# Setting constant and cleared tile rows, and loading positions, one stage earlier in a kernel of two decoder layers

### What does this kernel compute?

```python
def attention(x, wq, wk, wv, wo, bo):              # layer 0: causal
    q = (x @ wq).reshape(b, t, HEADS, HEAD_DIM)     # k, v likewise
    scores = jnp.einsum('bqhd,bkhd->bhqk', q, k)
    scores = jnp.where(mask, -jnp.inf, scores)
    attn = jax.nn.softmax(scores / np.sqrt(HEAD_DIM), axis=-1)
    ctx = jnp.einsum('bhqk,bkhd->bqhd', attn, v).reshape(b, t, EMB)
    return ctx @ wo + bo

def _L1_attn_ref(w, Wq, Wk, Wv, Wr, u_bias, v_bias):   # layer 1: relative positions
    rp = (r @ Wr.T).reshape(2 * Lq - 1, H, d_head).transpose(1, 0, 2)
    AC = jnp.einsum('bhid,bhjd->bhij', q + u_bias[None, :, None, :], k)
    BD = _rel_shift(jnp.einsum('bhid,hjd->bhij', q + v_bias[None, :, None, :], rp))
    attn = jax.nn.softmax((AC + BD) * scale, axis=-1)
    out = jnp.einsum('bhij,bhjd->bhid', attn, v)
    return out.transpose(0, 2, 1, 3).reshape(B, Lq, D)
```

### What does the change do?

- The tiles c_qk, r_qu, r_k, r_qv, r_r and r_ident are allocated around the projection in front and the attention, and handed to both.
- The rows of -1 of c_qk are set by GpSimd in the first projection, as f32 words that hold two bf16 of -1, and no longer by VectorE in causal attention, where the loads now wait for nothing.
- r_qu and r_k are cleared by GpSimd, r_r and r_qv by VectorE, in the second projection; there SyncE loads the identity, and the positions once r_r is cleared, ahead of its loop.
- Relative attention starts with its loads of queries, keys and values, and TensorE with the transposes.

```diff
 def phase_project(..., positions=None, causal_qk=None, relative=None):
     @block.sync
+            if relative is not None:
+                sp.dma_start(rel_ident[:, :], ident_in).then_inc(rel_loaded, 16)
+                sp.wait_ge(rel_cleared, 1)
+                for s in range(2):
+                    sp.dma_start(rel_r[P // 2 * s:P // 2 * s + SK, :, :, :],
+                                 rel_r_in.rearrange("r (o g h) t -> g r o h t", g=2, h=G)[s]).then_inc(rel_loaded, 16)
             with sp.Fori(0, NB // 2) as it:
...
+            if relative is not None:
+                sp.wait_ge(rel_loaded, 48)
     @block.gpsimd
             pool.sem_inc(pool_slots, 2)
+            if causal_qk is not None or relative is not None:
+                pool.wait_ge(ones_set, n_set)
+            if causal_qk is not None:
+                for half in range(2):
+                    rows = causal_qk[P // 2 * half + P // 4:P // 2 * half + P // 2, :, 1, :, :]
+                    pool.memset(rows.rearrange("r s p t -> r s (p t)").bitcast(F32), MINUS_ONES)\
+                        .then_inc(rows_set, 1)
+                    pool.wait_ge(rows_set, half + 1)
+            if relative is not None:
+                for i, tile in enumerate((qu_tile, k_tile)):
+                    pool.memset(tile[:, :, :, :].rearrange("p s h t -> p (s h t)").bitcast(F32), 0.0)\
+                        .then_inc(rows_set, 1)
+                    pool.wait_ge(rows_set, i + 1)
     @block.vector
+            if relative is not None:
+                for tile in (rel_r, qv_tile):
+                    last = dve.memset(tile[:, :, :, :].rearrange("p s h t -> p (s h t)").bitcast(F32), 0.0)
+                    if tile is rel_r:
+                        last.then_inc(rel_cleared, 1)

 def phase_causal
     @block.tensor
-            pe.wait_ge(preset, 5)
+            pe.wait_ge(preset, 3)
     @block.gpsimd
             zero = pool.to_reg(0.0)
-            pool.wait_ge(preset, 2)
             for s in range(FIRST):
                 load(pool, s, s)
     @block.vector
-            for half in range(2):
-                dve.memset(qk[ROWS * half + 32:ROWS * half + ROWS, :, 1, :, :].rearrange("r s p t -> r s (p t)"), -1.0)\
-                    .then_inc(preset, 1)
             dve.memset(zeros[:, :].bitcast(F32), 0.0).then_inc(preset, 1)
...
-            dve.wait_ge(preset, 5)
+            dve.wait_ge(preset, 3)

 def phase_relative
     @block.sync
-            sp.wait_ge(pad_set, 1)
             load_queries(0, 0)
             load_queries(0, 1)
-            sp.wait_ge(pad_set, 2)
-            sp.dma_start(ident[:, :], ident_in).then_inc(consts, 16)
-            for s in range(2):
-                sp.dma_start(r[ROWS * s:ROWS * s + SK, :, :, :],
-                             r_stack.rearrange("r (o g h) t -> g r o h t", g=2, h=G)[s]).then_inc(r_loaded, 16)
-            sp.wait_ge(pad_set, 4)
             load(0, 0)
     @block.tensor
-            pe.wait_ge(consts, 16)
-
             for ps in (ps_out, *ps_wide):
                 for j in range(NT):
                     last = pe.transpose(ps[:, j * P:(j + 1) * P], ident[:, :], ident[:, :])
-            pe.wait_ge(pad_set, 4)
-            pe.wait_ge(r_loaded, 32)
             for n in range(2):
                 pe.wait_ge(qv_loaded[n], 16)
     @block.vector
-            for stack in (qv, r, qu, k):
-                dve.memset(stack[:, :, :, :].rearrange("p s h t -> p (s h t)").bitcast(F32), 0.0)\
-                    .then_inc(pad_set, 1)
```

More of the change, by code:

```diff
@@ L1 @@
+import struct
 from contextlib import ExitStack
@@ L33 @@
 BIG = -1e30
+MINUS_ONES = struct.unpack("<f", b"\x80\xbf" * 2)[0]
 Q = 32
+CAUSAL_SLOTS = 8
 TG = G * NT
@@ L446, in phase_project @@
 def phase_project(nc, sems, z_in, scale, shift, w_in, biases, tables, ident_in, stacks_out, v9_out, name,
-                  positions=None):
+                  positions=None, causal_qk=None, relative=None):
     NC = len(w_in) - 1
@@ L493, in phase_project @@
             r_stored = sem("r_stored")
+        if relative is not None:
+            qu_tile, k_tile, qv_tile, rel_r, rel_ident, rel_r_in = relative
+            rel_cleared = sem("rel_cleared")
+            rel_loaded = sem("rel_loaded")
         consts = sem("consts")
+        rows_set = sem("rows_set")
         z_loaded = [sem("z_loaded0"), sem("z_loaded1")]
@@ L667, in _, with phase_causal @@
                             .then_inc(part3_ready, 1)
-def phase_causal(nc, sems, qk_stacks, v9_in, mask_in, ident_in, ctx_out):
+def phase_causal(nc, sems, qk, qk_stacks, v9_in, mask_in, ident_in, ctx_out):
     SCALE = DH ** -0.5
@@ L684, in phase_causal @@
     BANKS = 3
-    SLOTS = 8
+    SLOTS = CAUSAL_SLOTS
     AHEAD = 3
@@ L704, in bank @@
             return ctx.enter_context(nc.psum_tensor("c_" + name, shape, F32))
-        qk = sb("qk", [P, SLOTS, 2, 2, L], BF16)
         v9 = sb("v9", [P, SLOTS, NT, G * VW])
@@ L1821, in _, with phase_relative @@
             steps(step, dve)
-def phase_relative(nc, sems, qu_stacks, qv_stacks, k_stacks, v9_in, r_stack, ident_in, skew_dram, ctx_out):
+def phase_relative(nc, sems, tiles, qu_stacks, qv_stacks, k_stacks, v9_in, skew_dram, ctx_out):
     SCALE = DH ** -0.5
@@ L1848, in bank @@
             return ctx.enter_context(nc.psum_tensor("r_" + name, [P, 512], F32))
[L1850 to L1853, removed]
+        qu, k, qv, r, ident = tiles
         v9 = sb("v9", [P, 2, NT, G * VW])
-        ident = sb("ident", [P, P])
         wide = sb("wide", [P, 2, 2, CW])
@@ L1864, in phase_relative @@
         ps_out = bank("ps_out")
-        consts = sem("consts")
-        pad_set = sem("pad_set")
         loaded = [sem("loaded0"), sem("loaded1")]
@@ L1870, in phase_relative @@
         qv_loaded = [sem("qv_loaded0"), sem("qv_loaded1")]
-        r_loaded = sem("r_loaded")
         wide_ps = sem("wide_ps")
@@ L1979, in _ @@
                     sp.wait_ge(skewed[s][c], 16 * (NI // 2))
-            sp.wait_ge(r_loaded, 32)
             sp.wait_ge(stored, 64 * (NI + 1))
@@ L2176, in program @@
     phase_attention(nc, sems, x, w_qkvT, w_fcT, b_fc, gamma, beta, ident, x1, z1)
[L2177 to L2181, removed]
+    with nc.sbuf_tensor("c_qk", [P, CAUSAL_SLOTS, 2, 2, L], BF16) as qk:
+        sems = Semaphores(nc, sems)
+        phase_project(nc, sems, z1, ln1_scale, ln1_shift, [wq, wk, wv], [None, None], [TERMS_Q, TERMS_K], ident,
+                      stacks[0:2], v9[0], "b", (rel_wrT, positions, r_stack), causal_qk=qk)
+        sems = Semaphores(nc, sems)
+        phase_causal(nc, sems, qk, qk_stacks, v9[0], mask, ident, sums[0])
     sems = Semaphores(nc, sems)
@@ L2185, in program @@
     phase_experts(nc, sems, z2, base, ln2_scale, ln2_shift, gate_w, w1, w2, w3, iota, ident, weights, x2)
[L2186 to L2190, removed]
+    with ExitStack() as ctx:
+        qu, k = (ctx.enter_context(nc.sbuf_tensor(name, [P, 2, G, L], BF16)) for name in ("r_qu", "r_k"))
+        qv = ctx.enter_context(nc.sbuf_tensor("r_qv", [P, 2, G, L + 2], BF16))
+        r = ctx.enter_context(nc.sbuf_tensor("r_r", [P, NG // 2, G, 2 * L], BF16))
+        r_ident = ctx.enter_context(nc.sbuf_tensor("r_ident", [P, P], F32))
+        sems = Semaphores(nc, sems)
+        phase_project(nc, sems, x2, None, None, [rel_wqT, rel_wqT, rel_wkT, rel_wvT], [u_bias, v_bias, None],
+                      [TERMS_Q, TERMS_Q, TERMS_K], ident, stacks[2:5], v9[1], "d",
+                      relative=(qu, k, qv, r, r_ident, r_stack))
+        sems = Semaphores(nc, sems)
+        phase_relative(nc, sems, (qu, k, qv, r, r_ident), stacks[2], stacks[3], stacks[4], v9[1], skew, sums[1])
     sems = Semaphores(nc, sems)
```

### What does the profiler show before the change?

How to read it: one execution, slowest core, us unless ns; L and a number is a source line. 1 busy time by engine, 2 the same in 40 slices (tenths; PEclk the granted TensorE clock), 3 DMA queues, 4 the chain that set the end, 5 groups by cost and what they waited for, 6 DMA issues and landing times. The chain is left out here.

```text
span 2058.6 us, 49422 instructions
## 1 busy us (share of the span) xinstructions
PE 1542.1 (75%) x19079; PEld 972.4 (47%) x19079; DVE 1280.6 (62%) x3055; ACT 1040.3 (51%) x1996; POOL 345.7 (17%) x677
## 2 busy tenths in 40 slices
PE   6534277777539999995525888898899897888747
PEld 3212144444326666662213555555566555555423
DVE  6943677777156676663313677676777676777636
ACT  4433066667333322323424677676777675776333
POOL 4433145555240000002200000000000000000023
PEclk8867599999769999997767999999999999999869
DMA  2148222222352122114879999999999999999522
GB/s 72 42 136 269 57 54 67 67 66 48 97 173 85 57 83 87 57 62 136 266 182 361 351 381 375 383 377 378 392 379 380 370 337 371 366 378 373 153 63 62
DMA packets 132551, 431.76 MB, mean 210 GB/s; under 512 B 37296, under 2 KB 85328, under 8 KB 114736
## 3 DMA queue, kind: packets, MB, share of 16 engines
q1 hardware_dynamic: 108512, 248.86, 36.0%
q10 hardware_dynamic: 13104, 150.80, 18.4%
q0 software_dynamic: 10720, 29.11, 5.5%
HBM read 225.41 MB, written 203.03 MB: 208 GB/s over the span
## 5 line engine op out<-in xcount | busy, mean ns | idle before, releaser
L2138 DVE CUSTOM_DVE_ANT_0 r_shifted<-r_ps_ac,r_shifted 128x512 f32<-128x512 f32 x512 | 351.9, 687 | 270.3 <-PE r_ps_ac L2013 228.4
L2104 ACT ACTIVATE r_probs<-r_ps_keys 128x512 f32<-128x512 f32 x512 | 309.8, 605 | 218.8 <-PE r_ps_keys L2020 195.4
L2083 ACT ACTIVATE r_wide<-r_ps_wide 128x512 f32<-128x512 f32 (+1 forms) x576 | 329.9, 591 | 92.0 <-PE r_ps_wide L2004 91.6
L2020 PE MATMUL r_ps_keys<-r_ident,r_shifted 128*128 128x128 f32 x2048 | 323.6, 282 | 15.9 <-issue 9.3
L2020 PEld LDWEIGHTS r_ps_keys<-r_ident,r_shifted 128*128 128x128 f32 x2048 | 265.3, 146 | 63.4 <-issue 22.5
L2004 PE MATMUL r_ps_wide<-r_r,r_qv 128*32 128x96 bf16 (+12 forms) x6144 | 235.6, 254 | 66.1 <-issue 51.2
L2146 DVE TENSOR_SCALAR r_shifted<-r_shifted,r_mx 128x512 f32<-128x512 f32 x512 | 249.2, 487 | 18.3
L912 ACT ACTIVATE c_probs<-c_ps_keys 128x512 f32<-128x512 f32 (+1 forms) x384 | 174.2, 531 | 141.6 <-PE c_ps_keys L838 141.5
L2013 PE MATMUL r_ps_ac<-r_k,r_qu 128*128 128x512 bf16 x512 | 206.6, 404 | 27.2 <-DMA r_k<-stack 22.4
L2004 PEld LDWEIGHTS r_ps_wide<-r_r,r_qv 128*32 128x32 bf16 x6144 | 104.0, 97 | 166.3 <-issue 165.6
L1474 ACT ACTIVATE e_silu<-e_ps_a 128x1024 f32<-128x1024 f32 x64 | 65.7, 1027 | 216.1 <-PE e_ps_a L1407 216.0
(11 more groups left out here) (216 smaller groups left out, 2104.1 us busy)
## 6 DMA issues: line engine op xcount, KB each, us to landing
skew<-r_wide ACTq DMA_DIRECT2D x64, 2224.0 KB, 13.8
r_shifted<-skew SPq DMA_DIRECT2D x64, 2160.0 KB, 14.9
e_weight_all<-weights SPq DMA_DIRECT2D x8, 2048.0 KB, 7.7
c_qk<-qk_stacks POOLq DMA_DIRECT2D x64, 192.0 KB, 3.8
stack<-d_part SPq DMA_DIRECT2D x96, 128.0 KB, 2.6
qk_stacks<-b_part SPq DMA_DIRECT2D x48, 128.0 KB, 3.5
qk_stacks<-b_part POOLq DMA_DIRECT2D x48, 128.0 KB, 3.7
stack<-d_part POOLq DMA_DIRECT2D x48, 128.0 KB, 3.6
```

Source lines behind the costliest of these rows:

```text
L2020: last = pe.transpose(ps_keys[u % 2][:, j * P:(j + 1) * P], shifted[:, s, W * u + j * P:W * u + (j + 1) * P], ident[:, :])
L2083: act.activation(wide[:, s, c, lo:hi], ps_wide[bk % BANKS][:, 0:hi - lo], ACT.Copy).then_inc(wide_sb, 1)
L2104: act.activation(probs[:, h % 2, :, b * P:(b + 1) * P], ps_keys[u % 2][:, :].rearrange("p (j i) -> p j i", j=NT), ACT.Exp, scale=SCALE).th ...
L2138: dve.tensor_tensor_reduce(out=shifted[:, s, W * u:W * u + L], in0=ps_ac[u % 2][:, :], in1=shifted[:, s, W * u:W * u + L], scale=1.0, scal ...
```

### How fast was the old version?

| | before |
|---|---|
| median of 3 runs (lowest to highest) | 2064.76 us (2063.63 to 2065.24) |
| the profiled execution's own time | 2060.17 us |
| its span | 2058.6 us |
| mean granted TensorE clock | 0.886 |
| busy in the span: TensorE, VectorE, ScalarE, GpSimd | 75%, 62%, 51%, 17% |
| causal attention: first transfer issued | 212.64 us |
| second projection: first and last transfer issue begins | 941.28 us, 1035.98 us |
| relative attention: the sixteen transposes | 1.12 + 2.77 us, from 1055.31 us |
| relative attention: transfers into r_qv, issue to landing, min / median / max | 3.3 / 15.8 / 23.1 us |

### Did it help?

The kernel now needs 1.3% less time.

| | before | after |
|---|---|---|
| median of 4 runs (lowest to highest) | 2065.0 us (2063.63 to 2067.0) | 2032.88 us (2026.35 to 2040.09) |
| ratio, 95% interval | | 0.9867 [0.9835, 0.9899] |
| the profiled execution's own time; span | 2060.17; 2058.6 us | 2037.24; 2035.4 us |

The ratio stands for 27 us, between 21 and 34.

A forecast was written before the change was run, and what follows sets the result against it. The last opening wait was taken to set the time where two attention stages start, since nothing overlaps the fill there. 14 + 17 - 1 = 30 us off 2064.8; predicted 2034.5 us, between 2028 and 2043.

The forecast's parts named there:

- Causal attention, 14 us forecast: Start of causal attention: loads wait for nothing, constants end last, scores start near 221.5 instead of 235.52, 14 us sooner.
- Relative attention, 17 us forecast: Start of relative attention: transposes or query loads set the opening, wide matmuls start near 1051.5 instead of 1068.56, 17 us sooner.
- The shift lasts to the end: Both attention stages are pipelines filled from their start, so the 14 and 17 us should last to their ends.
- The total, 30 us forecast: Whole kernel: 14 + 17 - 1 = 30 us off 2064.8.
- Cost in front, 1 us forecast: Second projection: positions' transfer, issued near 946, may hold the first stack stores by 1 or 2 us; memsets fit idle time.
- The way to end slower: Second projection delayed 13 us, both starts giving only 10 us together, slightly less TensorE clock: about 2070 us; slower 0.02.

The follow-up runs named there:

- causal half alone: Kernel before, with only the setting of the rows of -1 moved into the first projection; 2045.75 us median of 10, ratio 0.9942 [0.9923, 0.996].
- relative half alone: Kernel before, with only relative attention's clearing, identity and positions moved into the second projection; 2038.79 us median of 10, ratio 0.9916 [0.9887, 0.9945].

### Why was the prediction right, and which term was off?

The main cause of the measured gain is the two opening waits that are gone. Setting and clearing rows and loading positions and identity in the projections in front made the stretch from the start of causal attention to its first score matmul 12.6 us instead of 22.9, and that from the start of relative attention to its first wide matmul 4.2 us instead of 21.1. These sum to 27.2 us; the ratio of the times, 0.9867 [0.9835, 0.9899], stands for 27 us. With the causal half alone the kernel gained 12 us (8 to 16), with the relative half alone 17 us (11 to 23), and with the moved work done in both places, so that both waits were back, nothing: ratio 1.0002 [0.9974, 1.003].

- **Causal attention, 14 us forecast: this term was mis-sized.** The mechanism held: the loads went out with the stage, and the constants ended the opening. The step that was off was that the last constant "should land near 220.5", 2.8 us after the start of its issue at 217.72. It landed 6.4 us after the start of its issue, at 222.1, although that issue now began at 215.68, and the first scores came at 223.19 instead of 221.5. Counted from the stage's first transfer the opening shrank by 10.3 us, not 14; on the clock of the span the scores came 12.3 us sooner, since the stage itself began 2.0 us earlier; that part was not forecast, and it is luck, as in eight profiles of all kernels here this start lay anywhere from 209.7 to 212.6 us. The 2.3 us of the kernel before had been measured with nothing but constants in flight: there the loads left at 230.24, long after the constants. After the change five slots of loads go out on GpSimd's queue beside them. With those loads held back until the constants had landed, the landing was 2.1 us again, and the opening no longer (12.2 us), as the loads then ended it. Over all profiles the constant took 6.0 to 6.8 us to land beside the loads and 1.9 to 2.3 us without them. The Trainium skill, in "DMA: Bandwidth & Descriptors", section "Queues, rings and completion order", says that each DMA engine goes round among the queues that have work for it, a packet at a time. The traces agree in so far as the landing grew from 2.1 to 6.4 us with a second queue at work; the taking of turns itself no run shows.
- **Relative attention, 17 us forecast, 16.9 measured.** The forecast made the opening the larger of the warm-up transposes, 3.9 us, and the landing of the two query loads, 3.3 us at best. The two came out the other way round: the transposes took 3.65 us, and the loads, which took 4.1 to 4.3 us to land, ended the opening 0.7 us behind them. The two errors are small, and the sum does not feel them. With the positions alone loaded inside the attention again, the wide matmuls waited 12.78 us for them, the opening took 16.45 us instead of 3.93, and the kernel took 9 us more (0 to 18) than as changed on the same chip. So of the 17 us, 12.5 are the positions' landing; the other 4 to 5 are what had held up their issue, mostly two memsets of 1.77 and 3.47 us.
- **The shift lasts to the end: borne out within the scatter.** From the first to the last output copy relative attention took 793.3 us before and, in eight profiled executions of all kernels here, between 787.3 and 807.0 us. Two executions of the same changed kernel had 798.8 and 807.0. The scatter goes with the time of the whole execution: of the seven profiled executions of a kernel that ran more than once, the three that were slower than their own kernel's median, by 4 to 7 us, had 798.8 to 807.0 us there, and the four that were faster, by 1 to 6 us, 787.3 to 794.0. That is the likely reason why the four runs of the changed kernel lie 14 us apart; the runs that were not profiled cannot show it. A few us of the longer middles may also belong to the change, as all four profiles with both openings shortened had 796.5 us or more and all four others 794.0 or less. The runs do not settle this.
- **The total, 30 us forecast.** The openings give 27.2 us and the projection takes back 1 to 2. The medians differ by 32 us, the interval of the ratio says 21 to 34, and four more runs of the changed kernel on another chip gained 23 us (15 to 30). That the median of 2032.88 us lies so near the forecast of 2034.5 is therefore in part luck. (The forecast's own sum, 30 off 2064.8, is 2034.8; nothing hangs on the 0.3.)
- **Cost in front, 1 us forecast, from the positions' transfer reaching past the first stores of the second projection.** From its first transfer to the first instruction of the next stage the second projection took 106.2 us before and 107.9 after. Over the other profiles it took 105.7 and 105.8 us in two without the positions' transfer, and 106.1, 106.3, 106.5 and 106.7 in four with it. On average the five with it are 0.8 us above the three without, so the transfer costs about 1 us, hardly clear of the scatter. The first stores were issued 15.8 us after the stage's first transfer, as before; the positions landed about 3.5 us behind that, so the overlap is there, but what it delays was not isolated. The memsets cost nothing that shows: VectorE was through 4 us before it was needed, GpSimd 12 us, and causal attention began no later behind the rows of -1 set in front of it.
- **The way to end slower** asked for a projection held for 13 us and for openings that give back 10 us together. Neither came near: 1.7 us at most, and 27.2. It also asked for less clock for TensorE. The mean granted clock was 0.894 in the profiled execution of the changed kernel, where it had been 0.886, but the clock is not the gain. The openings themselves ran at 0.50 and about 0.6 of full speed and are now shorter, which lifts the mean. The long stretches had the same clock before and after (0.92 from the first scores to the second projection, 0.96 from the first to the last output copy of relative attention), and between the first wide matmul and the first output copy, where it rose from 0.74 to 0.78, the time did not fall (68.5 us, then 69.1).

### What carries over to other kernels?

In this kernel of stages fenced by barriers, what a stage waited for before its first matmul was paid nearly in full, although the stages are busy in their middles. So look there first, and move what depends on no result of the stage in front into an idle stretch of it. Size the new last wait with the traffic that will then be beside it: the landing time read where no loads were in flight was here a third of what it became. Where a long stage scatters by 20 us between executions, judge a change of 10 us by its own stretch of the trace, and by many runs.

### What did the runs show of the hardware?

The relative stage, which keeps the DMA engines busy, scatters far more than the rest of the program: between its first and its last output copy eight profiles differ by 19.7 us, in the 704 to 708 us from the first scores of causal attention to the second projection by 3.7. The windows from the first to the last output copy, for the causal half alone and then for the changed kernel's second profile (window; its length; busy time of TensorE, of its weight loads, of VectorE, ScalarE and GpSimd; granted clock; share of the time in which the DMA engines were busy; GB/s; the TensorE times are not to be compared with others, as some matmul records are missing):

```profile
1123.10:1910.40 787.30, 662.50 (x11784) 455.96 (x11962) 556.26 (x1473) 544.98 (x1044) 0.00 (x0) 0.95 0.99 367
```

```profile
1109.40:1916.40 807.00, 670.69 (x11784) 459.50 (x11962) 556.56 (x1473) 546.39 (x1045) 0.00 (x0) 0.95 0.97 358
```

VectorE and ScalarE do the same work in the same time, the granted clock is the same 0.95, and the DMA engines move the same bytes at 367 or 358 GB/s. So the 19.7 us are neither more work nor the clock's mean. These two are different kernels; for one and the same, the changed kernel, the two profiles are 8.2 us apart. What makes the transfers keep a different pace was not tried and stays open.

A memset's time on VectorE went by the elements of a partition and not by bytes: VectorE set 32 x 8192 bf16 in 6.88 us (two such at the old start of causal attention) and 128 x 4096 f32, as many bytes in each partition, in 3.47. GpSimd set the rows of -1 as 32 x 4096 words of two bf16 each, two such in 7.07 us or 3.5 us each, half of what VectorE had taken for the same rows as bf16:

```profile
121.50 7.07 POOL L590 MEMSET c_qk<- 32x4096 f32 x2
```

The Trainium skill, in "VectorE: DVE Perf Modes", section "Zero memsets can be issued as uint32 (trn2)", says that a memset takes a cycle for each element whatever its type; the trace agrees, 0.84 ns for an element of bf16 and 0.85 ns for one of f32 (3.47 us for 4096).
